# An attention and FFN layer on eight cores: the prologue's orders on all engines rewritten

## The chip, the cores and the metric

One Trainium2 chip, all eight NeuronCores. Each core computes one batch element of the layer by itself; nothing is exchanged between cores. The metric is the device time of the slowest core, in microseconds. Engines are named as in the profile: PE is TensorE, DVE is VectorE, ACT is ScalarE, POOL is GpSimd, SP is SyncE; SP and POOL issue most DMAs.

## The reference

For each batch element, x of 2048 x 2048:

```
n = layernorm(x)
q = rmsnorm(n @ wq) per head (16 heads of 128);   latent = n @ w_kv_down   (512 wide)
v = latent @ wv;   k = concat(latent @ w_k_rope, latent @ w_k_nope) per head
rope on the first 64 of q and of k;   k = rmsnorm(k)
x = x + softmax(causal(q k^T / sqrt(128))) v @ wo
x = x + gelu(0.1 * clip(round(10 * (layernorm(x) @ W1^T)), -32768, 32767)) @ W2^T
```

## The kernel before, in words

Tokens are cut into 16 tiles of 128, heads into four groups g of four. The whole program is written out by hand for each engine; engines meet through semaphores. Matmuls take bf16. Three stages follow each other: a prologue (slots -18 to -1), which norms all of x and projects what head group 0 needs; attention in 288 slots (n = 0 and up), with the projections of groups 1 to 3 and the first output projections laid between; then the rest of the output projection and the FFN in four token blocks.

In the prologue a slot s belongs to tile c = s + 18. A tile's path is:

- SP loads x (`load_x`, L534) into one of four buffers xa (two from tile 12 on). Tile 4 waits for the fourth quarter of wkv, tile 5 for the second of wq.
- VectorE: `stats(k)` (L767 to L773); GpSimd: `ln_pow(k)` (L644), 1/sqrt of the variance; VectorE: `shift(k)` (L780); ScalarE: `apply(k)` (L1048) writes the normed tile lna in bf16.
- TensorE: `ln_t(k)` transposes it into banks 0 and 1 (L1126, L1132). ScalarE copies the first half to lb (L1072, semaphore s_lEa), VectorE's `ln_copy` (L785, s_lEb) the second.
- TensorE projects pieces listed in PROJ and PIECES: L (latent, 64 matmuls of 128 columns, L1152), Q (16 of 512, L1159), K and V (4 of 512 each, L1180, L1186, from latT). Each piece goes to a bank of a ring of five (2 to 6), and `bank_free(e)` waits until the bank's former piece has been copied out.
- ScalarE's `evac(e)` copies L to latT (L1055), and for Q and K writes squares to sqf (L1062), of which there is one, so it waits for the reduction of the piece before (s_sq), and the bf16 copy tok (L1066). VectorE's `v_copy` (L857) copies V.
- VectorE's `reduce_rope(m)` (L821 to L839) reduces the squares and, where ON_DVE holds (all Q, and K tiles 13 and 15), does the rope; GpSimd's `root(m)` (L664) takes the power; `norm(m)` (L846, L848) on VectorE or `key_rope` and `key_norm` (L653 to L672) on GpSimd finish it.
- TensorE's `trans` (L1211) transposes tok through bank 7, each transpose waiting until VectorE's `t_out` (L869 for qT, L873 for kT) has emptied the one before (s_TE). TSLOT and T_AT give the slot of each.

Tiles 0 to 3 are done together: four `ln_t`, then latents by quarters of wkv (p = 0 to 3) over the four tiles, then Q by quarters of wq. From slot -14 (c = 4) a slot is: ln_t(c + 1), L and Q of tile c, the transposes that are due, K and V of tile c - 4. K and V of tiles 12 to 15 come in slots -2 and -1. VectorE's slot is in this order: ln_copy(c + 1), shift(c + 2), V copies, reductions, ropes and norms of the slot before (RED), stats(c + 3), then RED_LATE (the Q of tiles 0 to 3, and K12 and K14), then all t_out of the slot. ScalarE's is: first_half(c + 1), apply(c + 2), then the copies of the slot's pieces. GpSimd issues the weights' casting DMAs (L609) after x1 has arrived, and from slot -12 to -5 two casts of FFN weights a slot (L615).

`tables()` (L790 to L809) makes the cosine and sine tables and the bound for the exponent from small loads on SP's queue; before the change it stands behind stats(3). `exp_bias()` (L813, L815) follows stats(5). The attention's `score(n)` is L1254 (L1251 for halves), `weigh(h)` L1283.

Of the kernel before, what the change touches and what calls it, by code (L numbers as in the profile page):

```python
# [10 lines left out]
AF = mybir.ActivationFunctionType  # L11
# [116 lines left out]

SIZE = {"L": 16, "Q": 16, "K": 4, "V": 4, "W": 16}
# [3 lines left out]
def plan():  # L133
# [87 lines left out]
VIDX = {e: i for i, e in enumerate([e for e in range(len(PROJ)) if PROJ[e][0] == "V"])}  # L221
ON_DVE = [PROJ[e][0] == "Q" or (PROJ[e][1] == 0 and PROJ[e][2] in (13, 15)) for e in NT]
# [5 lines left out]
RED, RED_LATE, NORM, TSLOT = {}, {}, {}, {}  # L228
for _m, _e in enumerate(NT):
    _k, _g, _t, _s = PROJ[_e]  # L230
    if _s == -15:
        RED_LATE.setdefault(-15, []).append(_m)
        NORM.setdefault(-14, []).append(_m)
        TSLOT[_m] = -14 if _t < 2 else -13
        continue
    if _s in (-2, -1) and _t in (12, 14):
        RED_LATE.setdefault(_s, []).append(_m)
        TSLOT[_m] = {12: 0, 14: 1}[_t]
        continue
    RED.setdefault(_s + 1, []).append(_m)  # L240
    if _s <= -3:
        NORM.setdefault(_s + 1, []).append(_m)
        TSLOT[_m] = _s + 1
    elif _s < 0:
        NORM.setdefault(_s + 2 if ON_DVE[_m] else _s + 1, []).append(_m)
        TSLOT[_m] = {12: 0, 13: 1, 14: 1, 15: 2}[_t]
# [36 lines left out]
_k = 0  # L283
# [55 lines left out]
def build_nc():  # L339
# [111 lines left out]
    with contextlib.ExitStack() as stk:  # L451
# [53 lines left out]
        s_tk = sem("s_tk")  # L505
        s_vE = sem("s_vE")
# [25 lines left out]
        def sync_prog(sy):  # L532
# [74 lines left out]
        def gpsimd_prog(g):  # L607
# [23 lines left out]
            g.wait_ge(d_xa[1], 16)  # L631
            for p in range(4):
                load_cast(wkv[:, 4 * p:4 * p + 4, :], wkv_h[:, 4 * p:4 * p + 4, :], d_kv[p])
            for p in range(4):
                load_cast(wqa[:, 4 * p:4 * p + 4, :], wq_h[0, :, 4 * p:4 * p + 4, :], d_q0[p])
            load_cast(wk, wk_h[0], d_wk[0])
            load_cast(wv, wv_h[0], d_wv[0])
            g.memset(vt[:, :, :, 128:129], 1.0).then_inc(s_cst, 1)

            def ln_pow(k):  # L640
                g.wait_ge(s_st, k + 1)
                if k >= 2:
                    g.wait_ge(s_ln, k - 1)
                g.tensor_tensor(rr[k % 2], ve[k % 2], half[:, 0:1], OP.pow).then_inc(s_rr, 1)  # L644

# [30 lines left out]
            for s in range(P0 - 3, END):  # L676
                c = s - P0
                if s == P0 + 1:
                    g.wait_ge(d_sm, 64)
                    g.memset(qwc[0:32, :], 1.0).then_inc(s_cst, 1)  # L680
                    g.wait_ge(s_bnd, 1)
                    g.tensor_tensor(brt, bnd, posh, OP.pow).then_inc(s_brt, 1)
# [8 lines left out]
                for m in RED_LATE.get(s, []):  # L691
                    if not ON_DVE[m]:
                        key_rope(m)
                    root(m)
                    if not ON_DVE[m]:
                        key_norm(m)
# [46 lines left out]
        def vector_prog(v):  # L743
# [192 lines left out]
            for s in range(P0 - 3, 0):  # L936
                c = s - P0
                if 0 <= c + 1 < 16:
                    ln_copy(c + 1)
                if 0 <= c + 2 < 16:  # L940
                    shift(c + 2)
                for e in ENDED.get(s - 1, []):
                    if PROJ[e][0] == "V":
                        v_copy(e)
                for m in RED.get(s, []):
                    reduce_rope(m)
                    if ON_DVE[m] and s < -1:
                        norm(m)
                if 0 <= c + 3 < 16:
                    stats(c + 3)  # L950
                if c == 0:
                    tables()
                if c == 2:
                    exp_bias()
                    v.wait_ge(s_cst, 3)
                for m in RED_LATE.get(s, []):
                    reduce_rope(m)
                    if ON_DVE[m]:
                        norm(m)
                for kind, a, b in T_AT.get(s, []):  # L960
                    t_out(kind, a, b)

            for n in range(0, END):
# [7 lines left out]
                for e in ENDED.get(n - 1, []):  # L971
                    if PROJ[e][0] == "V":
                        v_copy(e)
# [65 lines left out]
        def scalar_prog(s):  # L1039
# [29 lines left out]
            for c in range(-3, 18):  # L1069
                if 0 <= c + 1 < 16:  # L1070
                    s.wait_ge(s_lT, 2 * (c + 1) + 1)
                    s.activation(view(lb, (c + 1) * 2048, [[1, 1024]]), bankh[0], AF.Copy  # L1072
                                 ).then_inc(s_lEa, 1)
                if 0 <= c + 2 < 16:
                    apply(c + 2)
                for e in ENDED.get(c + P0, []):
                    if PROJ[e][0] in "LQK":
                        evac(e)
# [41 lines left out]
        def tensor_prog(t):  # L1120
# [15 lines left out]
            def bank_free(e):  # L1136
# [5 lines left out]
                elif kind == "V":  # L1142
                    t.wait_ge(s_vE, VIDX[PREV[e]] + 1)
# [82 lines left out]
            def score(n):  # L1226
# [5 lines left out]
                else:  # L1232
                    for b in (2, 3):
# [3 lines left out]
                        elif kind == "V":  # L1237
                            t.wait_ge(s_vE, VIDX[LAST_P0[b]] + 1)
# [19 lines left out]
            def weigh(h):  # L1258
# [5 lines left out]
                if h == 0:  # L1264
# [4 lines left out]
                    elif kind == "V":  # L1269
                        t.wait_ge(s_vE, VIDX[LAST_P0[4]] + 1)  # L1270
                    else:
                        t.wait_ge(s_tk, MIDX[LAST_P0[4]] + 1)
                for n4 in (2 * h, 2 * h + 1):
# [4 lines left out]
                    if hh == 0 and qq == 7:  # L1278
                        t.wait_ge(s_vE, VIDX[EIDX["V", g, kt]] + 1)
# [21 lines left out]
            ln_t(4)  # L1301
            for p in range(4):
                t.wait_ge(d_q0[p], 16)
# [183 lines left out]
```

## Time and profile before

| | us |
|---|---|
| median of 3 runs | 2950.34 |
| lowest, highest | 2947.33, 3068.84 |
| the profiled execution | 2948.99 |
| its spans, fastest and slowest core | 2929.0, 2947.4 |
| TensorE busy on the slowest core | 2769.0 |

The profile is one execution of the slowest core, core 7. Busy time is the sum of the instructions' own durations; a row's start counts from the core's first instruction, and idle time before an instruction names what released it. The granted clock is TensorE's, as a share of full speed (1.00 is 2.4 GHz, 0.50 is 1.2 GHz). Some matmul records can be missing.

### The profile page before, as it was taken

How to read it: one execution, taken by the hardware profiler on the slowest of the kernel's cores; microseconds unless marked ns; L12 is line 12 of the kernel's file. 1: busy time of each engine (PE TensorE's matmuls, PEld its weight loads, DVE VectorE, ACT ScalarE, POOL GpSimd, SP SyncE). 2: the span in 40 equal slices, each digit the busy share in tenths (PEclk: the TensorE clock that was granted, in tenths of full speed). 3: DMA queues.
4: the chain of work that ended last, by engine and by line, in shares of the span. 5: the costliest groups of instructions: out<-in, count | busy, mean ns of one | idle time of the engine just before them, and what ended most of it. 6: DMA issues, size and time to landing. Idle time of an engine off the chain costs nothing.

```text
span 2947.4 us, 46109 instructions; the slowest of 8 cores (2929.0 to 2947.4 us)
## 1 busy us (share of the span) xinstructions
PE 2769.0 (94%) x16384; PEld 1430.9 (49%) x16384; DVE 955.6 (32%) x2227; ACT 689.2 (23%) x869; POOL 411.2 (14%) x717
## 2 busy tenths in 40 slices
PE   3898999999899759999999999999999999999999
PEld 3564666656565324444444444444444444444444
DVE  4564575665635224333000333000333000333000
ACT  2333665666564101211000111000111000111000
POOL 1244464554600100000000000000000000000000
PEclk9887999999999979999999999999999999999999
DMA  8285845565997986645565445565545565445562
GB/s 206 70 127 73 101 80 87 94 95 87 147 146 151 140 155 205 209 152 169 179 195 173 161 153 169 179 195 174 160 153 169 179 196 173 160 153 168 179 196 90
DMA packets 114619, 445.63 MB, mean 151 GB/s; under 512 B 13792, under 2 KB 20192, under 8 KB 106208
## 3 DMA queue, kind: packets, MB, share of 16 engines
q1 hardware_dynamic: 90432, 335.72, 36.3%
q0 software_dynamic: 14752, 90.19, 22.6%
q10 hardware_dynamic: 9216, 16.78, 1.5%
q8 instruction: 141, 2.31, 0.3%
q14 instruction: 78, 0.64, 0.1%
HBM read 499.25 MB, written 100.66 MB: 204 GB/s over the span
## 4 chain that ended last, share of the span: by engine, by line
PE 83%; DMA 6%; DVE 3%; issue 3%; POOL 2%; DVEq 2%; ACT 1%; POOLq 0%; SPq 0%; ACTq 0%
PE b L1415 15%; PE sp L1415 15%; PE b L1387 15%; PE sp L1387 15%; PE b L1159 5%; PE b L1283 3%; DMA x2s<-xd 3%; PE sp L1254 3%; PE sp L1367 3%; PE b L1196 2%; DVEq L822 1%; POOL rs L664 1%; PE b L1186 1%; DMA xd<-x 1%; PE b L1211 1%
## 5 line engine op out<-in xcount | busy, mean ns | idle before, releaser
L1100 ACT ACTIVATE act<-t 128x512 bf16<-128x512 f32 x256 | 161.0, 629 | 1382.3 <-DVE t L1019 1382.3
L1415 PE MATMUL b<-wr,act 128*128 128x512 bf16 x2048 | 443.3, 379 | 0.0
L1415 PE MATMUL sp<-wr,act 128*128 128x512 bf16 x2048 | 443.3, 379 | 0.0
L1387 PE MATMUL sp<-ln2T,wr 128*128 128x512 bf16 x2048 | 442.5, 379 | 0.0
L1387 PE MATMUL b<-ln2T,wr 128*128 128x512 bf16 x2048 | 442.4, 379 | 0.0
L1087 ACT ACTIVATE pt<-sp,nb 128x1024 bf16<-128x1024 f32 (+2 forms) x288 | 306.1, 1067 | 224.5 <-PE sp L1254 207.6
L1415 PEld LDWEIGHTS b<-wr,act 128*128 128x128 bf16 x2048 | 200.4, 98 | 241.6
L1387 PEld LDWEIGHTS b<-ln2T,wr 128*128 128x128 bf16 x2048 | 200.4, 98 | 241.6
L1415 PEld LDWEIGHTS sp<-wr,act 128*128 128x128 bf16 x2048 | 200.4, 98 | 241.6
L1387 PEld LDWEIGHTS sp<-ln2T,wr 128*128 128x128 bf16 x2048 | 200.4, 98 | 241.4
L1283 PE MATMUL b<-vt,pt 128*128 128x129 bf16 x2176 | 173.9, 221 | 13.8 <-DVE avt L897 11.8
L1283 PEld LDWEIGHTS b<-vt,pt 128*128 128x128 bf16 x2176 | 146.9, 98 | 81.4 <-issue 25.0
L664 POOL TENSOR_TENSOR rs<-se,half 128x4 f32<-128x4 f32 x128 | 140.0, 1094 | 308.7 <-DVE se L823 308.7
L1014 DVE TENSOR_SCALAR t<-b 128x512 f32<-128x512 f32 x128 | 88.6, 692 | 278.3 <-PE b L1387 278.3
L1014 DVE TENSOR_SCALAR t<-sp 128x512 f32<-128x512 f32 x128 | 88.5, 692 | 275.4 <-PE sp L1387 275.4
L1159 PE MATMUL b<-wqa,lb 128*128 128x512 bf16 x672 | 168.8, 389 | 2.7 <-DVE vt L857 2.7
L1036 DVE TENSOR_TENSOR xr<-b,xr 128x512 f32<-128x512 f32 x32 | 22.1, 692 | 418.8 <-PE b L1415 418.8
L1036 DVE TENSOR_TENSOR xr<-sp,xr 128x512 f32<-128x512 f32 x32 | 22.1, 692 | 418.8 <-PE sp L1415 418.8
L1367 PE MATMUL sp<-lb,qT 128*128 128x512 bf16 x396 | 95.8, 394 | 50.5 <-DVE xd L915 50.5
L1019 DVE TENSOR_SCALAR t<-t 128x512 f32<-128x512 f32 x256 | 109.4, 427 | 43.2 <-issue 43.0
L1254 PE MATMUL sp<-qT,kT 128*128 128x256 bf16 x768 | 120.9, 275 | 0.2
L1062 ACT ACTIVATE sqf<-b 128x512 f32<-128x512 f32 x117 | 69.8, 596 | 115.5 <-DVE ss L821 67.7
(153 smaller groups left out, 2297.6 us busy)
## 6 DMA issues: line engine op xcount, KB each, us to landing
wr<-w1b SPq DMA_DIRECT2D x256, 512.0 KB, 3.3
wr<-w2b SPq DMA_DIRECT2D x256, 512.0 KB, 3.5
w1b<-w1p POOLq DMA_DIRECT2D x64, 512.0 KB, 6.8
w2b<-w2p POOLq DMA_DIRECT2D x64, 512.0 KB, 17.6
xa<-x SPq DMA_DIRECT2D x16, 1024.0 KB, 7.4
xd<-x SPq DMA_DIRECT2D x16, 1024.0 KB, 11.9
x2s<-xd SPq DMA_DIRECT2D x16, 1024.0 KB, 8.8
xr<-x2s SPq DMA_DIRECT2D x64, 256.0 KB, 4.6
```

What stands on the lines that cost most here:

```text
L664: g.tensor_tensor(rs[m % 4], se[m % 4], half, OP.pow).then_inc(s_rs, 1)
L1014: v.tensor_scalar(t1[k % 2], bank[4 * (tb % 2) + fc % 4], M32, -M32, OP.add, OP.add).then_inc(s_f1a, 1)
L1019: v.tensor_scalar(t2[k % 2], t1[k % 2], 32767.0, -32768.0, OP.min, OP.max).then_inc(s_f1b, 1)
L1062: s.activation(view(sqf, 0, [[1, 512]]), bank[BANK[e]], AF.Square).then_inc(s_sqr, 1)
L1087: s.activation(pt[n % 3][:, lo:hi], pair[n % 2][:, lo:hi], AF.Exp, bias=nb, scale=ROOT_DK).then_inc(s_exp, 1)
L1100: s.activation(act[:, fc, :], t2[fc % 2], AF.Gelu_apprx_tanh, scale=0.1).then_inc(s_gel, 1)
L1159: return t.matmul(bank[BANK[e]], lb[:, tc, dc, :], (wqb if g == 1 else wqa)[:, dc, :], start=(dc == 0), stop=(dc == 15))
L1254: mm = t.matmul(o[:, p * 256:p * 256 + 256], key, q_block(4 * g + hh, 2 * qq, 2), start=True, stop=True)
L1283: mm = t.matmul(bank[4][:, qc * 129:qc * 129 + 129], pt[n % 3][:, at:at + 128], vt[:, kt, hh, :], start=(first and qc == qcs[0]), stop=(fi ...
L1367: mm = t.matmul(bank[wi % 4], q_block(h, c, 1), wo_of(dq, h), start=(h == 0), stop=(h == 15))
L1387: mm = t.matmul(bank[4 * (tb % 2) + fc % 4], wt[:, dc * 128:(dc + 1) * 128], ln2T[:, dc, (3 - tb) * 512:(4 - tb) * 512], start=(dc == 0), ...
L1415: return t.matmul(bank[b0 + tcl], act[:, fc, tcl * 128:(tcl + 1) * 128], wt[:, fs * 512:(fs + 1) * 512], start=(fc == 0), stop=(fc == 63))
```

## The change

- *Plan.* Slots c = 13, 14 and 15 take two K tiles each (9 and 10, 11 and 12, 13 and 14); slot -2 holds K15, V12, V13, slot -1 V14, V15. ON_DVE holds for K tiles 10, 12 and 14. K13 is transposed in slot -2, K14 in slot -1, K15 in slot 1.
- *Banks.* The pieces of slots -2 and -1 go on in the ring of five; the alternation of banks 5 and 6 begins with slot 0.
- *V copies* of the prologue move to ScalarE, with a semaphore of their own (s_vA).
- *GpSimd.* ln_pow(0) ahead of the DMAs of wkv (and in place of the wait for x1), ln_pow(1) ahead of wq's, ln_pow(2) ahead of wk's and wv's.
- *SP.* x6 waits for the fourth quarter of wq.
- *VectorE.* The first tiles' order is written out: the tables and exp_bias behind ln_copy(3); Q of tiles 0 to 3 two by two around ln_copy(5) and stats(6). In a slot: shift, reductions and norms, ln_copy, the first t_out, stats, the other t_out.
- *ScalarE.* apply(k + 1) ahead of first_half(k) for k = 0 to 3; in a slot the copy of L first, then first_half and apply, then the others.
- *TensorE.* The latents' first quarter waits tile by tile for lb; ln_t(4) goes ahead of the last quarter of Q; in a slot ln_t(c + 1) stands behind L, and one transpose behind each piece.

```
+P0_KEYS = {c: ([c - 4] if c < 13 else [2 * c - 17, 2 * c - 16]) for c in range(4, 16)}
...
-        add_piece(c - 18, "K", 0, c - 4, 0, 4, 4)
+        for t in P0_KEYS[c]:
+            add_piece(c - 18, "K", 0, t, 0, 4, 4)
         add_piece(c - 18, "V", 0, c - 4, 0, 4, 4)
-    for t in (12, 14):
-        for kind in "KV":
-            for j in range(2):
-                add_piece(-2 if t == 12 else -1, kind, 0, t + j, 0, 4, 4)
+    add_piece(-2, "K", 0, 15, 0, 4, 4)
+    for t in range(12, 16):
+        add_piece(-2 if t < 14 else -1, "V", 0, t, 0, 4, 4)
...
-    if _s >= -2:
+    if _s >= 0:
         BANK.append(5 + _att % 2)
...
+    if _s < 0:
+        TSLOT[_m] = {13: -2, 14: -1, 15: 1}.get(_t, _s + 1) if _k == "K" else _s + 1
...
+                if c == 6:
+                    sy.wait_ge(d_q0[3], 16)
                 sy.wait_ge(s_ln, XPREV[c] + 1)
                 load_x(c)
...
-            g.wait_ge(d_xa[1], 16)
+            ln_pow(0)
             for p in range(4):
                 load_cast(wkv[:, 4 * p:4 * p + 4, :], wkv_h[:, 4 * p:4 * p + 4, :], d_kv[p])
+            ln_pow(1)
             for p in range(4):
                 load_cast(wqa[:, 4 * p:4 * p + 4, :], wq_h[0, :, 4 * p:4 * p + 4, :], d_q0[p])
+            ln_pow(2)
             load_cast(wk, wk_h[0], d_wk[0])
             load_cast(wv, wv_h[0], d_wv[0])
+            ln_pow(3)
...
+            for k in range(4):
+                stats(k)
+                shift(k)
+                if k >= 1:
+                    ln_copy(k - 1)
+            ln_copy(3)
+            tables()
+            exp_bias()
+            stats(4)
+            shift(4)
+            ln_copy(4)
+            stats(5)
+            shift(5)
+            v.wait_ge(s_cst, 3)
+            for m in RED_LATE[:2]:
+                reduce_rope(m)
+                norm(m)
+            ln_copy(5)
+            stats(6)
+            for m in RED_LATE[2:]:
+                reduce_rope(m)
+                norm(m)
+            for s in range(-14, 0):
                 c = s - P0
-                if 0 <= c + 1 < 16:
-                    ln_copy(c + 1)
-                if 0 <= c + 2 < 16:
+                if c + 2 < 16:
                     shift(c + 2)
-                for e in ENDED.get(s - 1, []):
-                    if PROJ[e][0] == "V":
-                        v_copy(e)
                 for m in RED.get(s, []):
                     reduce_rope(m)
                     if ON_DVE[m]:
                         norm(m)
-                for kind, a, b in T_AT.get(s, []):
+                if 5 < c + 1 < 16:
+                    ln_copy(c + 1)
+                evs = T_AT.get(s, [])
+                for kind, a, b in evs[:1]:
+                    t_out(kind, a, b)
+                if c + 3 < 16:
+                    stats(c + 3)
+                for kind, a, b in evs[1:]:
                     t_out(kind, a, b)
...
+                elif kind == "V":
+                    s.activation(vt[:, t, :, 0:128],
+                                 view(bank[BANK[e]], 0, [[128, 4], [1, 128]]), AF.Copy
+                                 ).then_inc(s_vA, 1)
...
+            apply(0)
+            for k in range(4):
+                apply(k + 1)
+                first_half(k)
+            for e in ENDED[-15][:4]:
+                evac(e)
+            first_half(4)
+            apply(5)
+            for e in ENDED[-15][4:]:
+                evac(e)
+            for c in range(4, 18):
+                for j, e in enumerate(ENDED.get(c + P0, [])):
+                    evac(e)
+                    if j == 0 and c + 1 < 16:
+                        first_half(c + 1)
+                        if c + 2 < 16:
+                            apply(c + 2)
...
-            for c in range(4):
-                t.wait_ge(s_lEa, c + 1)
-                t.wait_ge(s_lEb, c + 1)
             for p in range(4):
                 t.wait_ge(d_kv[p], 16)
                 for c in range(4):
+                    if p == 0:
+                        t.wait_ge(s_lEa, c + 1)
+                        t.wait_ge(s_lEb, c + 1)
...
-            ln_t(4)
             for p in range(4):
+                if p == 3:
+                    ln_t(4)
                 t.wait_ge(d_q0[p], 16)
...
-                if c + 1 < 16:
-                    ln_t(c + 1)
-                ps = PIECES[s]
+                ps, evs = PIECES[s], T_AT.get(s, [])
                 for j, (e, lo, hi) in enumerate(ps):
                     piece(e, lo, hi)
-                    if j == 1:
-                        for kind, a, b in T_AT.get(s, []):
-                            trans(kind, a, b)
+                    if j == 0 and c + 1 < 16:
+                        ln_t(c + 1)
+                    if j < len(evs):
+                        trans(*evs[j])
```

## Rows read from the trace of the kernel before

**Rows 1.** The page: its first line and the clock of the 40 slices.

```profile
span 2947.4 us, 46109 instructions; the slowest of 8 cores (2929.0 to 2947.4 us)
...
PE   3898999999899759999999999999999999999999
...
PEclk9887999999999979999999999999999999999999
```

**Rows 2.** The slowest core's span and granted clock.

```profile
core 7: 2947.4 us, clock 0.974
```

**Rows 3.** TensorE's waits, 0 to 330 us: total, times, longest.

```profile
PE sp L1126 <- ACT lna L1048: 36.4, 4, 19.9
PE b L1211 <- DVE qT L869: 20.8, 14, 7.2
```

**Rows 4.** The critical chain, 0 to 340 us: start, us, what.

```profile
12.88 21.99 DMA wkv<-wkvp
35.01 11.10 DMA xa<-x
```

**Rows 5.** ScalarE's timeline: start, us, line, tile, idle before and releaser.

```profile
43.13 1.02 ACT L1072 ACTIVATE lb<-sp 128x1024 bf16<-128x1024 bf16 x1 [1.36 <-PE sp L1126]
50.89 2.09 ACT L1048 ACTIVATE lna<-xa,nm,rr 128x2048 bf16<-128x2048 f32 x1 [6.74 <-DVE nm L780]
```

**Rows 6.** VectorE's timeline.

```profile
35.58 0.29 DVE L794 TENSOR_SCALAR ck<-tb_a 128x256 f32<-128x256 f32 x1 [3.78 <-DMA kwb<-kwr]
...
84.93 0.69 DVE L821 TENSOR_REDUCE ss<-sqf 128x4 f32<-128x512 f32 x1 [12.85 <-ACT sqf L1062]
...
88.02 0.68 DVE L821 TENSOR_REDUCE ss<-sqf 128x4 f32<-128x512 f32 x1
...
153.11 0.69 DVE L857 CAST vt<-b 128x512 bf16<-128x512 f32 x1
...
158.02 2.47 DVE L767 BATCH_NORM_STATS2 bn<-xa 128x6 f32<-128x512 f32 x4
```

**Rows 7.** TensorE's timeline on core 7.

```profile
50.20 3.57 PE L1152 MATMUL sp<-lb,wkv 128*128 128x128 bf16 x32 [6.31 <-DVE lb L785]
...
67.14 0.61 PE L1126 MATMUL sp<-ident,lna 128*128 128x128 bf16 x8
...
71.93 2.69 PE L1159 MATMUL sp<-wqa,lb 128*128 128x512 bf16 x8 [2.87 <-ACT latT L1055]
...
86.56 0.61 PE L1126 MATMUL sp<-ident,lna 128*128 128x128 bf16 x8
...
102.06 0.59 PE L1211 MATMUL b<-ident,tok 128*128 128x128 bf16 x4 [7.19 <-DVE qT L869]
...
137.94 0.70 PE L1126 MATMUL sp<-ident,lna 128*128 128x128 bf16 x8
...
161.84 0.42 PE L1211 MATMUL b<-ident,tok 128*128 128x128 bf16 x4 [0.85 <-DVE qT L869]
...
243.61 4.38 PE L1152 MATMUL b<-lb,wkv 128*128 128x128 bf16 x64
...
263.87 0.58 PE L1211 MATMUL b<-ident,tok 128*128 128x128 bf16 x4 [2.88 <-POOL tok L672]
...
273.44 0.70 PE L1254 MATMUL sp<-qT,kT 128*128 128x256 bf16 x4
...
284.10 0.86 PE L1283 MATMUL b<-vt,pt 128*128 128x129 bf16 x8
```

**Rows 8.** TensorE's timeline on core 3.

```profile
150.01 3.62 PE L1159 MATMUL sp<-wqa,lb 128*128 128x512 bf16 x16
...
156.10 0.38 PE L1211 MATMUL b<-ident,tok 128*128 128x128 bf16 x4 [2.25 <-DVE qT L869]
```

**Rows 9.** Busy us by engine, clock, DMA share, 150 to 200: core 7, core 3.

```profile
150.00:200.00 50.00, 47.45 (x437) 32.59 (x436) 32.81 (x80) 21.11 (x26) 24.41 (x41) 0.81 0.74 103
150.00:200.00 50.00, 40.93 (x370) 25.78 (x367) 31.29 (x75) 20.96 (x26) 25.29 (x44) 0.91 0.54 117
```

More of the change, by code:

```diff
@@ L220 @@
 MIDX = {e: m for m, e in enumerate(NT)}
-VIDX = {e: i for i, e in enumerate([e for e in range(len(PROJ)) if PROJ[e][0] == "V"])}
-ON_DVE = [PROJ[e][0] == "Q" or (PROJ[e][1] == 0 and PROJ[e][2] in (13, 15)) for e in NT]
+V_EARLY = [e for e in range(len(PROJ)) if PROJ[e][0] == "V" and PROJ[e][3] < 0]
+V_LATE = [e for e in range(len(PROJ)) if PROJ[e][0] == "V" and PROJ[e][3] >= 0]
+VIDX = {e: i for i, e in enumerate(V_EARLY)}
+VIDX.update({e: i for i, e in enumerate(V_LATE)})
+ON_DVE = [PROJ[e][0] == "Q" or (PROJ[e][1] == 0 and PROJ[e][2] in (10, 12, 14)) for e in NT]
 RANK = []
@@ L227 @@
     _c[ON_DVE[_m]] += 1
-RED, RED_LATE, NORM, TSLOT = {}, {}, {}, {}
+RED, RED_LATE, NORM, TSLOT = {}, [], {}, {}
 for _m, _e in enumerate(NT):
@@ L231 @@
     if _s == -15:
-        RED_LATE.setdefault(-15, []).append(_m)
-        NORM.setdefault(-14, []).append(_m)
+        RED_LATE.append(_m)
         TSLOT[_m] = -14 if _t < 2 else -13
         continue
[L236 to L239, printed above, removed]
     RED.setdefault(_s + 1, []).append(_m)
[L241 to L246, printed above, removed]
+    if _s < 0:
+        TSLOT[_m] = {13: -2, 14: -1, 15: 1}.get(_t, _s + 1) if _k == "K" else _s + 1
     else:
@@ L505, in build_nc @@
         s_tk = sem("s_tk")
+        s_vA = sem("s_vA")
         s_vE = sem("s_vE")
@@ L630, in gpsimd_prog @@
                             base=0, channel_multiplier=-1).then_inc(s_cst, 1)
-            g.wait_ge(d_xa[1], 16)
[L632 to L638, printed above, removed]
             def ln_pow(k):
@@ L644, in ln_pow @@
                 g.tensor_tensor(rr[k % 2], ve[k % 2], half[:, 0:1], OP.pow).then_inc(s_rr, 1)
+            ln_pow(0)
+            for p in range(4):
+                load_cast(wkv[:, 4 * p:4 * p + 4, :], wkv_h[:, 4 * p:4 * p + 4, :], d_kv[p])
+            ln_pow(1)
+            for p in range(4):
+                load_cast(wqa[:, 4 * p:4 * p + 4, :], wq_h[0, :, 4 * p:4 * p + 4, :], d_q0[p])
+            ln_pow(2)
+            load_cast(wk, wk_h[0], d_wk[0])
+            load_cast(wv, wv_h[0], d_wv[0])
+            ln_pow(3)
+            g.memset(vt[:, :, :, 128:129], 1.0).then_inc(s_cst, 1)
             def key_rope(m):
@@ L674, in key_norm @@
                                 ).then_inc(s_ng, 1)
-            for s in range(P0 - 3, END):
-                c = s - P0
[L678 to L682, printed above, removed]
+            g.wait_ge(d_sm, 64)
+            g.memset(qwc[0:32, :], 1.0).then_inc(s_cst, 1)
+            g.wait_ge(s_bnd, 1)
+            g.tensor_tensor(brt, bnd, posh, OP.pow).then_inc(s_brt, 1)
+            ln_pow(4)
+            ln_pow(5)
+            for m in RED_LATE[:2]:
+                root(m)
+            ln_pow(6)
+            for m in RED_LATE[2:]:
+                root(m)
+            for s in range(-14, END):
+                c = s - P0
                 for m in RED.get(s, []):
@@ L690, in gpsimd_prog @@
                     ln_pow(c + 3)
[L691 to L696, printed above, removed]
                 if s == -4:
@@ L934, in shift2 @@
                                        OP.mult, OP.mult).then_inc(s_n2, 1)
-            for s in range(P0 - 3, 0):
+            for k in range(4):
[12 more added lines that the diff above has]
+            v.wait_ge(s_cst, 3)
+            for m in RED_LATE[:2]:
+                reduce_rope(m)
+                norm(m)
+            ln_copy(5)
+            stats(6)
+            for m in RED_LATE[2:]:
+                reduce_rope(m)
+                norm(m)
+            for s in range(-14, 0):
                 c = s - P0
-                if 0 <= c + 1 < 16:
-                    ln_copy(c + 1)
-                if 0 <= c + 2 < 16:
+                if c + 2 < 16:
                     shift(c + 2)
-                for e in ENDED.get(s - 1, []):
-                    if PROJ[e][0] == "V":
-                        v_copy(e)
                 for m in RED.get(s, []):
[L946 to L956, printed above, removed]
                     reduce_rope(m)
@@ L971, in vector_prog @@
                 for e in ENDED.get(n - 1, []):
-                    if PROJ[e][0] == "V":
+                    if PROJ[e][0] == "V" and PROJ[e][3] >= 0:
                         v_copy(e)
@@ L1067, in evac, with first_half @@
                                  ).then_inc(s_tk, 1)
[L1069 to L1078, printed above, removed]
+            def first_half(k):
+                s.wait_ge(s_lT, 2 * k + 1)
+                s.activation(view(lb, k * 2048, [[1, 1024]]), bankh[0], AF.Copy
+                             ).then_inc(s_lEa, 1)
+            apply(0)
[15 more added lines that the diff above has]
+                            apply(c + 2)
             s.wait_ge(s_nb, 1)
@@ L1142, in bank_free @@
                 elif kind == "V":
-                    t.wait_ge(s_vE, VIDX[PREV[e]] + 1)
+                    t.wait_ge(s_vA if slot < 0 else s_vE, VIDX[PREV[e]] + 1)
                 elif kind == "W":
@@ L1269, in weigh @@
                     elif kind == "V":
-                        t.wait_ge(s_vE, VIDX[LAST_P0[4]] + 1)
+                        t.wait_ge(s_vA, VIDX[LAST_P0[4]] + 1)
                     else:
```

5 lines of the change are left out of this document (3 added, 2 removed).

## The prediction

> **What bounds the kernel now.** I read the page first, then the cores, then TensorE's waits, the critical chain, and the prologue's timelines engine by engine. The page shows TensorE busy in 94% of the span: digits of 9 nearly everywhere, with gaps in the first slice and around slice 14, and a granted clock below full in slices 1 to 3 [rows 1]. So a microsecond that TensorE gets back in the prologue moves all that follows. The diff touches nothing behind attention slot 0 but banks, so I look at the prologue, which ends with the first scores at 273.44 us [rows 7]. Its waits: 36.4 us for normalised tiles (L1048), 20.8 us for qT copies on VectorE (L869) [rows 3], and smaller ones at its end.
>
> The front of the chain is bound by transfers: wkv lands at 34.9, x4 is issued at 35.01 and lands at 46.1 [rows 4]. VectorE's stats(4) waits for it and ln_copy(3) stands behind, so the latents start at 50.20, released by L785 [rows 7]. The middle (slots of 13.2 us: (243.61 - 137.94)/8 [rows 7]) is a loop through two engines. TensorE's ln_t releases VectorE's whole slot (ln_copy, shift, V copy, Q rope and norm, K reduction, stats, qT copy), and only the qT copy lets TensorE go on with the second transpose, K, V and the next ln_t. The row of 161.84 shows it: 0.85 us idle for L869. Core 3 waits 2.25 us in its place [rows 8]. Two clocks lie behind this: core 7 is granted 0.81 in 150 to 200 us, core 3 0.91 [rows 9], and both slots last 13 to 14 us. So a slower TensorE clock costs little now: it only uses up the wait.
>
> **The change, part by part**, on core 7, the slowest [rows 2]; its spans plus 1.6 us are the profiled execution's 2948.99, 1.4 under the median of 2950.34.
>
> *Front, up to the latents.* The tables (L794 waits 3.78 us for kwb, until 35.58 [rows 6]) move behind ln_copy(3), so tiles 0 to 3 no longer queue behind them: at about 5 us a tile from 10.5 on (stats about 3 us [rows 6], apply 2.09 [rows 5], transposes and copies beside them) VectorE has tile 3 copied by about 30. But ScalarE's new order is apply(k + 1), then first_half(k): first_half(3) now stands behind apply(4), which waits for x4. Before, it ran at 43.13 and apply(4) at 50.89 [rows 5]. The x4 path keeps its length: wkv is issued about 0.6 us earlier (behind ln_pow(0) at 10.5, not x1's arrival), so apply(4) ends at 52.2, first_half(3) at 53.2, and TensorE takes c = 3 at 53.4, 3.2 us later than 50.20. In exchange three of the 16 (quarter, tile) blocks, 0.89 us each (8 pairs of them in 50.20 to 67.14, the first two at half clock), are done beforehand. Latents end at 53.4 + 11.6 + 2.6 of slow clock = 67.6, against 67.14: nothing gained. Both ends: 3 us better if x4 comes early, 3 worse if the early blocks bring nothing.
>
> *Q of tiles 0 to 3.* ScalarE now copies the latents at once, since first_half(4) and apply(5) no longer stand ahead; the 2.87 us wait at 71.93 goes, and the slow clock behind it [rows 7]. 64 matmuls at 0.216 and ln_t(4) of 0.9 in the middle: 67.6 + 14.7 = 82.3, against 86.56. Gain 4.3; bounds 2 to 5.
>
> *Slots of c = 4 to 6.* ln_copy(4) waits for ln_t(4) at 79, stats(5) and shift(5) follow, apply(5) ends near 85.4, and only then ScalarE copies Q0. VectorE takes 3.1 us a Q (84.93 to 88.02 [rows 6]): Q0 is normed at 89.1, Q1 at 92.2. Then come ln_copy(5), stats(6), Q2 and Q3, shift(6), and only then the first qT copy: 92.2 + 0.7 + 3.0 + 6.2 + 0.6 = 102.7. The transpose of Q1 waits for it until 102.9, against 102.06 before [rows 7]: the 4.3 us are lost again. From there it pays: slot c = 4 (K0 and V0 still to do, 3.6 us at half clock) ends at 106.9, and with one transpose behind each piece slot 5 is L 3.6, ln_t 0.9, Q 3.45, K 0.9, V 0.9 and four transposes at 0.3: 11.3; slot 6 has 10.3. I add 0.6 for slow clock behind the stall: slot c = 7 starts at 129.1, against 137.94. Gain 8.8; bounds 2 (stalls for the norms as now) and 14.
>
> *Eight slots, c = 7 to 14.* The transpose of Q is now due behind L and ln_t, some 5 us after its norm chain starts (3.1), and the qT copy comes ahead of stats: the loop is open. VectorE's slot is about 8.8 us without the V copy (0.69 [rows 6]), ScalarE's about 7, and both lie beside TensorE. With TensorE at 0.81 a slot is 13.2 - 0.94 = 12.2; two of the eight take a second K tile (1.0 + 0.34): 6 x 12.2 + 2 x 13.6 = 100.4, against 105.7. Gain 5.3. At full clock L is 3.57, Q 3.45 [rows 8], a slot 10.1 and one with two K 11.3: 83.2, gain 22.5. V copies on ScalarE cost 16 times about 0.6 there, hidden in its 58% idle (21.1 us busy in 50 [rows 9]); without that cover V's bank would be late by at most 0.6. POOL's added roots (1.1 each) hide likewise.
>
> *Last three slots.* Before 273.44 - 243.61 = 29.8, with four K chains at the end (263.87 waits 2.88 for GpSimd's norm [rows 7]). After, at 0.81: slot -3 of 12.5 (it holds two K), K15, then a wait of about 1 us for the norm of Q15; the transpose of K13 waits for the copy of Q15, which stands behind K14's reduction on VectorE: about 3 us; with two V each side 23.3. Gain 6.5; at full clock 20.3, gain 9.5. Bounds 2 and 12.
>
> *First attention slots.* 273.44 to 284.10 (first weighing) holds some 6.5 us of work [rows 7]; three late K transposes become one. Gain 3.5; bounds 0 and 6. The banks of the last pieces (ring instead of 5 and 6) are free five pieces later: no wait, at most 1 us.
>
> *Transfers.* x6 now waits for the last quarter of wq; it is needed near 93 and lands by 62. In the slots one x tile and two casts are issued as before; x14 is issued behind apply(12) and needed 8.5 us later at full clock, 10 at 0.81.
>
> Sum at core 7's present clock: 0 + 8.8 + 5.3 + 6.5 + 3.5 = 24.1 (the 4.3 is in the 8.8). 2948.99 - 24 = **2925 us**.
>
> *A rule against the change.* The rows give core 7 a clock of 0.81, about 1.95 of 2.4 GHz, over 50 us, and core 3 a mixture averaging 0.91 [rows 9]. The Trainium skill, "TensorE: Matmul & The Clock Gate", section "Seeing it yourself", tells of a third state at 13/16 in which a peak-current limit holds all cores of a die while several run dense matmuls. By it the denser prologue would put every core at 0.81, and the state would last as long as the load: see the third rival. The trace agrees on the level, not on the load, since all later slices stand at 9 (90% or more) [rows 1].
>
> **The rivals.**
> 1. *Full clock on all cores* (0.27). For: the idle gaps and so half-clock stretches go, and three slices later clock and load are both at 9 [rows 1]. Against: core 7 keeps 0.81 over eight slots, stalls or not. Price on core 7: 8.8 + 22.5 + 9.5 + 4.5 = 45, 2904; then a core that is late for other reasons ends last, about 2906.
> 2. *The loop closes elsewhere* (0.17): VectorE's queue holds TensorE in other places, or x tiles land late. DMA is busy for 0.74 of 50 us on core 7 [rows 9], 9.8 us of a 13.2 us slot, so at 10.1 a slot it is nearly full. Of the 24 us only the end's 6.5 and some 3 at the front remain: 2939.
> 3. *Slower* (0.05): the limit of 0.81 goes on into attention. Each microsecond of it costs 1/0.81 - 1 = 0.23 us, so it decides from 24/0.23 = 104 us beyond the first scores; over the whole attention of about 650 us it is 150 - 24 = 126 us more, 3075. Against: slices from 4 on show 9 with TensorE at 9 [rows 1].
> 4. *It does nothing* (0.03): the stretch around slice 14 absorbs the gain. Against: its transfers are issued relative to TensorE's progress, so they move too: 2949.
>
> **How the numbers follow.** My forecast has 0.48. Range: rival 1 at its low end less 2 us for other errors, 2902, and rival 2 plus some, 2942; outside lie rivals 3 and 4 and the tails, together under 0.2. A measurement here can tell about 2%, 59 us. Faster by more would need below 2891, 14 us beyond even rival 1: 0.03. Slower by more than 2% only by rival 3 in its long form: 0.02. Within 2%: 0.95.
>
> **What would show it.** First c = 3 latent at 53 to 54, released by ScalarE's L1072 line and not by VectorE; Q starting without a wait; transpose of Q1 near 103; no wait for qT in slots 7 to 14, each 12.2 at 0.81 or 10.1 at full clock; first scores near 253 (0.81) or 232 (full). It is wrong if the slots keep 13 us, if any core's first scores come after 262, or if a gain there doesn't reach the end.

## The result and the profile after

The changed kernel takes 2927.65 us (median of 4 runs, 2924.49 to 2929.67). Its ratio to the kernel before, from executions side by side, is 0.9927, with a 95% interval of 0.9903 to 0.9951. It is faster by 0.7%, and the interval leaves no doubt of the sign. The forecast was 2925. In some executions of either kernel the four cores of one die have a lower mean clock, down to 0.81, and take up to 17% longer; the ratios are worked out without them.

The page's first line, TensorE's row and its clock, of the changed kernel:

```profile
span 2925.8 us, 46108 instructions; the slowest of 8 cores (2915.4 to 2925.8 us)
...
PE   4888989999899579999999999999999999999999
...
PEclk8999999999999789999999999999999999999999
```

In the prologue's slices, 1 to 3 (74 to 295 us), 898 and a clock of 887 [rows 1] became 888 and 999. The slowest core is now core 4, not core 7. So single cores are a poor measure here, and I use means over all eight, worked out from each core's own first scores and span. The first scores (L1254, now L1284) come at 252.0 us instead of 269.7, 17.7 earlier. The mean span falls from 2938.2 to 2920.3, 17.9 less. What the prologue gained at the first scores reached the end. By the first weighing the mean core had gained another 4.3 us, which the spans do not show, and no run here tells where they went. Mean spans of one kernel differ between executions and chips (2920.3 here, 2913.8 for the same kernel in a0 below), so differences of a few us between runs on different chips tell nothing; where runs lie apart, I compare each with the kernel before on its own chip.

TensorE's waits in 0 to 300 us, core 4 (total, times, longest):

```profile
PE b L1182 <- ACT lb L1089: 20.8, 1, 20.8
PE b L1241 <- DVE tok L849: 14.6, 4, 10.4
PE b L1241 <- DVE qT L870: 14.3, 4, 8.2
PE sp L1156 <- ACT lna L1062: 13.4, 2, 13.0
```

The many short waits for qT of [rows 3] (14 times) are down to four. The long ones are of three kinds: the latents', the second transpose's and one behind VectorE's norm. The latents' wait is not a new one: it stands where the front waited before (9.46 us ahead of the fourth ln_t and 6.31 ahead of the latents on core 7). Each has its place in TensorE's timeline, core 4 (start, us, line, tile, count, idle before and releaser):

```profile
55.39 1.86 PE L1182 MATMUL b<-lb,wkv 128*128 128x128 bf16 x16 [20.75 <-ACT lb L1089]
...
69.59 1.03 PE L1189 MATMUL b<-wqa,lb 128*128 128x512 bf16 x4
...
105.51 0.58 PE L1241 MATMUL b<-ident,tok 128*128 128x128 bf16 x4 [8.19 <-DVE qT L870]
...
130.16 3.74 PE L1182 MATMUL sp<-lb,wkv 128*128 128x128 bf16 x64
...
140.25 3.74 PE L1182 MATMUL b<-lb,wkv 128*128 128x128 bf16 x64
...
157.37 0.33 PE L1241 MATMUL b<-ident,tok 128*128 128x128 bf16 x3 [2.28 <-issue]
...
198.11 0.58 PE L1241 MATMUL b<-ident,tok 128*128 128x128 bf16 x4 [10.35 <-DVE tok L849]
...
228.03 3.74 PE L1182 MATMUL b<-lb,wkv 128*128 128x128 bf16 x64
...
242.19 0.38 PE L1241 MATMUL b<-ident,tok 128*128 128x128 bf16 x4 [1.43 <-DVE tok L849]
...
248.49 0.58 PE L1241 MATMUL b<-ident,tok 128*128 128x128 bf16 x4 [4.94 <-DVE qT L870]
...
253.23 0.60 PE L1284 MATMUL sp<-qT,kT 128*128 128x256 bf16 x4
...
258.98 0.62 PE L1313 MATMUL b<-vt,pt 128*128 128x129 bf16 x8
```

Read from the top: the latents stop for 20.75 us and go on when ScalarE has copied tile 3, and Q follows them without a wait. The second transpose waits 8.19 us. From 130.16 a slot takes 10.09 us (140.25 - 130.16) with no wait at all, where it was 13.2 [rows 7]. At 157.37 TensorE stops for 2.28 us between two matmuls of one transpose, and the profile names no releaser; that slot takes 12.5 us. Then come 10.35 us behind VectorE's norm at 198, and 4.94 near the end. The first weighing follows the first scores by 5.75 us, instead of 10.66.

What held VectorE at 198 stands in its own timeline, core 4:

```profile
178.38 0.47 DVE L870 TENSOR_SCALAR qT<-b,qwc 128x512 bf16<-128x512 bf16 x1
190.21 2.47 DVE L768 BATCH_NORM_STATS2 bn<-xa 128x6 f32<-128x512 f32 x4 [11.36 <-DMA xa<-x]
```

It is stats(14), waiting for x14. The load was issued at 170.3, and the answer for the tile xa over that stretch gives its time to landing:

```profile
L530 SPq DMA_DIRECT2D xa<-x x1: 328/328/328, 170.3 to 170.3; - x1
...
DMA to landing us min/median/max: 19.8/19.8/19.8
```

In the kernel before, loads issued at 131 to 198 us landed in 5.1 to 5.9. The windows show why (last four columns: GpSimd's busy us and count, clock, DMA share, GB/s), core 4:

```profile
130.00:170.00 40.00, 37.72 (x433) 27.62 (x432) 29.95 (x76) 23.27 (x30) 25.70 (x43) 1.00 1.03 145
```

The DMA engines are busy for 1.03 of the time. The same core has 0.69 over these 40 us in the kernel before, where a slot takes 13.2 us: the casts are two a slot in both, and the slots are shorter. Of the time, the casts' queue alone takes 85%:

```profile
q0 software_dynamic: 212, 3.74, 85.4%
```

The load before x14, issued at 137.6, took 20.3 us too, but its tile was not needed so soon.

### The profile page after: what moved, and what is told of

Read it like the earlier page. It is cut to its first block, busy times and chain, and to the rows that moved or that the text cites. A ratio compares the mean times of both kernels' runs of the same rounds, so it can differ in the third digit from the quotient of the medians.

```text
span 2925.8 us, 46108 instructions; the slowest of 8 cores (2915.4 to 2925.8 us)
## 1 busy us (share of the span) xinstructions
PE 2746.3 (94%) x16384; PEld 1421.3 (49%) x16384; DVE 950.0 (32%) x2217; ACT 698.8 (24%) x885; POOL 409.6 (14%) x711
## 4 chain that ended last, share of the span: by engine, by line
PE 83%; DMA 5%; issue 3%; POOL 2%; DVE 2%; another core or an unknown queue 2%; DVEq 2%; ACT 1%; SPq 0%; POOLq 0%; ACTq 0%
PE b L1446 15%; PE sp L1418 15%; PE sp L1446 15%; PE b L1418 15%; PE b L1189 6%; PE b L1313 3%; DMA x2s<-xd 3%; PE sp L1284 3%; PE b L1226 2%; PE sp L1398 2%; POOL rs L665 1%; DMA xa<-x 1%; PE b L1182 1%; PE b L1216 1%
## 5 line engine op out<-in xcount | busy, mean ns | idle before, releaser
L1313 PE MATMUL b<-vt,pt 128*128 128x129 bf16 x2176 | 174.9, 222 | 11.3 <-DVE avt L898 11.0
L1189 PE MATMUL b<-wqa,lb 128*128 128x512 bf16 x640 | 157.2, 381 | 2.8 <-DVE vt L858 2.8
L1284 PE MATMUL sp<-qT,kT 128*128 128x256 bf16 x768 | 120.4, 274 | 0.1
L1241 PE MATMUL b<-ident,tok 128*128 128x128 bf16 x512 | 50.6, 221 | 47.4 <-DVE tok L849 20.8
## 6 DMA issues: line engine op xcount, KB each, us to landing
xa<-x SPq DMA_DIRECT2D x16, 1024.0 KB, 11.7
xd<-x SPq DMA_DIRECT2D x16, 1024.0 KB, 13.5
```

The source lines that it names most:

```text
L1189: return t.matmul(bank[BANK[e]], lb[:, tc, dc, :], (wqb if g == 1 else wqa)[:, dc, :], start=(dc == 0), stop=(dc == 15))
L1284: mm = t.matmul(o[:, p * 256:p * 256 + 256], key, q_block(4 * g + hh, 2 * qq, 2), start=True, stop=True)
L1313: mm = t.matmul(bank[4][:, qc * 129:qc * 129 + 129], pt[n % 3][:, at:at + 128], vt[:, kt, hh, :], start=(first and qc == qcs[0]), stop=(fi ...
```

## The experiments

All are edits of the changed kernel, and their ratios are to the kernel before. All edits keep the whole computation.

**a0, the changed kernel as it is.**

> The changed kernel as it is, as the standard for the runs beside it. Both theories: 0.993 of the kernel before (0.990 to 0.995), first scores at 252 us on the mean of the cores (before: 270), one wait of VectorE for an x tile of 10 to 12 us near 180 us on most cores.

Measured: 0.9931 (0.9904 to 0.9957); first scores at 248.8 on the mean, mean span 2913.8. VectorE's wait for an x tile ranged from 3.0 to 11.9 us over the cores, four of them at 5.3 or less, so the long wait was on half the cores and not on most. So this wait alone moves the first scores by some 9 us between cores and executions, and first scores of kernels that have it are good to about 3 us.

**e1, the casts apart.**

```diff
-for _s in range(-12, -4):
-    for _ in range(2):
+for _s in range(-12, 0):
+    for _ in range(1 if _s < -4 else 2):
```

> Same change, but the 16 casts of FFN weights in the prologue go one a slot in slots -12 to -5 and two a slot in -4 to -1, instead of two a slot in -12 to -5. Theory (the casts fill the DMA engines once a slot takes 10 us, so x14 lands 20 us after its issue instead of 6): the wait for x14 falls from 11 to under 3 us, first scores come 8 to 10 us earlier (242 to 244), the whole 0.990 of before. Rival (x14 is late because of its buffer and SP's order): the wait stays at 10 or more, the time is that of the changed kernel.

Measured: 0.9912 (0.9883 to 0.9940). No core waits for an x tile any more, and the first scores come at 237.2, 11.6 us before those of a0, more than expected. The rival falls: buffers and SP's order were the same. From 130 to 170 us the DMA share is 0.49 and the x tiles land in 5.6 to 6.4 us (cores 0 and 4). The wait for x14, 7.6 us on the mean of a0's cores, is not all that went. In the changed kernel every core has a stall of 1.2 to 2.9 us at 155 to 167 us like the one at 157.37 above, and in a0 seven of eight (1.6 to 3.4 us). In e1, and in e9, e11 and e12 below, which also take one cast a slot there, no core has one of 0.8 us or more. So it belongs to the price of the casts; what TensorE lacked in it no run shows.

But the mean span is 2911.0, only 2.8 less. TensorE's waits behind 250 us, core 0, show where the rest went:

```profile
PE b L1210 <- DMA wk<-wkp: 8.5, 1, 8.5
```

The wait is 4.9 to 8.9 us on the eight cores, and there is none in a0. The eight casts that I had put into slots -4 to -1 stood ahead of group 1's wk in the same queue. The cause of the wait was right, and the price was moved, not removed.

**e9, the eight casts in attention.**

```diff
-    for _ in range(2):
-        CAST.setdefault(_s, []).append(_k)
-        _k += 1
+    CAST.setdefault(_s, []).append(_k)
+    _k += 1
...
-        CAST.setdefault(_s, []).append(_k)
-        _k += 1
+        for _ in range(2 if _s in range(22, 107, 12) else 1):
+            CAST.setdefault(_s, []).append(_k)
+            _k += 1
```

> Same change, but one cast of FFN weights a slot in slots -12 to -5, and the other eight beside others in attention slots 22, 34, ... 106. Theory (e1's gain of 11 us at the first scores was lost to the casts that it put ahead of wk of group 1, a wait of 8.5 us at L1210): neither the x14 wait nor the wk wait is there, first scores at 237 as in e1, the whole 9 to 11 us under the changed kernel, 0.989 to 0.990 of before. Rival (what the prologue gains the transfers of 960 to 1105 us take back): as e1, 0.991 to 0.992.

Measured: 0.9883 (0.9798 to 0.9968); an interval too wide to part the two by itself. Six cores behave as the theory says: neither wait, first scores at 238.0, and a mean span of 2904.4, 9.4 under a0's. (e9 ran on another chip than a0. Over all executions behind the ratios and all cores, e9's mean span is 32.2 us under the kernel before on its chip, a0's 24.3.) The other two, cores 0 and 1, have their first scores at 256.8 and end at 2932.6 and 2927.0. Their windows name the reason, core 0 first, then core 2:

```profile
120.00:200.00 80.00, 80.00 (x754) 56.02 (x752) 53.60 (x136) 42.25 (x54) 41.37 (x68) 0.81 0.52 93
...
280.00:320.00 40.00, 38.69 (x341) 25.33 (x340) 22.73 (x69) 26.53 (x34) 20.89 (x33) 1.00 1.08 127
```

```profile
120.00:200.00 80.00, 79.58 (x867) 56.85 (x873) 61.04 (x155) 49.93 (x66) 48.61 (x80) 1.00 0.49 107
```

Core 0 is busy without a gap at a granted clock of 0.81 and back at 1.00 after 280 us, core 2 at 1.00 all through. On cores 0 and 1 a slot takes 12.08 us, on the others 10.09. Of the Trainium skill, the page "TensorE: Matmul & The Clock Gate", section "Seeing it yourself", tells of such a state at 13/16. By that section it holds a whole die; in this trace it held two cores of four.

**e2, ScalarE's first half ahead of the next tile's apply.**

```diff
             for k in range(4):
-                apply(k + 1)
                 first_half(k)
+                apply(k + 1)
```

> Same change, but ScalarE keeps first_half(k) ahead of apply(k + 1) for tiles 0 to 3. Theory (the 18 to 21 us wait of the latents at 34 us is first_half(3) standing behind apply(4), that is behind x4): the wait goes, latents end near 48, Q of tiles 0 to 3 is then bound by the last quarter of wq and ends near 60 instead of 84, and first scores come 15 to 24 us earlier (228 to 237); the whole 0.985 to 0.988 of before. Rival (the x tiles and weights set the pace of the front whatever the order): latents start earlier but the slots behind wait for x5 to x8, first scores come less than 8 us earlier.

Measured: 0.9885 (0.9866 to 0.9904), first scores at 235.5, 13.3 before a0, mean span 2900.0, 13.8 less. TensorE's timeline, core 6:

```profile
30.26 3.44 PE L1182 MATMUL sp<-lb,wkv 128*128 128x128 bf16 x32
...
46.04 1.03 PE L1189 MATMUL b<-wqa,lb 128*128 128x512 bf16 x4
51.41 3.57 PE L1189 MATMUL sp<-wqa,lb 128*128 128x512 bf16 x8 [4.34 <-ACT latT L1069]
...
63.78 0.61 PE L1156 MATMUL sp<-ident,lna 128*128 128x128 bf16 x8
```

The 20 us wait is gone and the latents run through from 30.26 to 46, which refutes the rival. The size was at the theory's edge, with Q ending at 68.1 (67.0 to 71.8 over the cores) instead of 60. The copies of the latents still stand behind apply(4) (4.34 us), and the matmuls behind that gap are slow: 8 take 3.57 us where they take 1.89 later. So a swap of two lines adds some 13.5 us (0.9885 against 0.9931) to the 20 us of the whole change.

**e3, the first qT copy earlier.**

```diff
             for m in RED_LATE[:2]:
                 reduce_rope(m)
                 norm(m)
+            for kind, a, b in T_AT[-14][:1]:
+                t_out(kind, a, b)
             ln_copy(5)
...
-                for kind, a, b in evs[:1]:
+                for kind, a, b in evs[:1] if s > -14 else []:
```

> Same change, but VectorE copies out Q0's transpose right behind the norm of Q1 instead of behind ln_copy(5), stats(6), Q2, Q3 and shift(6). Theory (the 8 us wait of TensorE at 97 to 105 us is that copy standing behind them): the wait falls to under 1 us, ln_t(6) comes 6 to 8 us earlier (105 instead of 112), first scores 6 to 8 us earlier unless x14 takes it back. Rival (the pieces behind need Q3's bank and tile 6 anyway): ln_t(6) gains less than 2 us.

Measured: 0.9919 (0.9891 to 0.9947), first scores at 252.4. The wait went, so it was that copy, and ln_t(6) came at 105.5 to 107.7 instead of a0's 109.8 to 112.7. That is 4.6 us earlier on the mean, under the 6 to 8 expected. But ln_t(7) came at 121.8 to 124.8 against 120.9 to 123.9, so all of it was given back one slot later. TensorE's waits in 60 to 125 us, core 2, show them dealt out anew:

```profile
PE b L1184 <- ACT lb L1091: 4.6, 1, 4.6
PE b L1243 <- DVE qT L870: 4.1, 2, 2.2
```

VectorE worked from 88 to 120 us without a gap above 1.7: five Q norms, a K reduction and three stats among it. So its work looks like the bound in that stretch. That is read from the trace; no run took work off VectorE in this stretch.

**e4, V copies on VectorE.**

```diff
-                    s.activation(vt[:, t, :, 0:128],
-                                 view(bank[BANK[e]], 0, [[128, 4], [1, 128]]), AF.Copy
-                                 ).then_inc(s_vA, 1)
...
+                for e in ENDED.get(s - 1, []):
+                    if PROJ[e][0] == "V":
+                        v_copy(e)
                 for m in RED.get(s, []):
```

v_copy signals s_vA in the prologue, and the last V pieces are copied in the first attention slot.

> Same change, but the prologue's V copies stay on VectorE, ahead of the reductions as before. Theory (VectorE has 2 us of slack in a 10.1 us slot once the loop is open): slots stay at 10.1 us, first scores within 1 us apart from the x14 wait, the whole as the changed kernel. Rival (moving V off VectorE is what shortened the slots): slots of 10.8 or more, first scores 5 us or more later.

Measured: 0.9938 (0.9901 to 0.9974), first scores at 259.7. Both were half right: the slots came out as the theory says, the first scores as the rival says. Against a0 they are 10.9 later, against e3, on the same chip, 7.3. The whole lost less: e4's mean span is 17.4 us under the kernel before on its chip, a0's 24.3. Most slots stay at 10.1 to 10.5, so the V copy isn't what shortened them. But from the latent of tile 15 to the first scores it takes 30.4 us (30.0 to 30.7) instead of 25.6, and the slots with two K tiles wait more. Core 5's timeline has, in that stretch:

```profile
227.58 0.38 PE L1242 MATMUL b<-ident,tok 128*128 128x128 bf16 x4 [2.73 <-DVE qT L870]
...
241.60 0.38 PE L1242 MATMUL b<-ident,tok 128*128 128x128 bf16 x4 [2.13 <-DVE qT L870]
...
249.48 0.38 PE L1242 MATMUL b<-ident,tok 128*128 128x128 bf16 x4 [3.47 <-DVE tok L849]
```

VectorE has slack in the slots with one K tile and none in those with two, where a second norm of 3 us is added. The V copies are needed off VectorE there.

**e5, ln_t ahead of L again.**

```diff
+                if c + 1 < 16:
+                    ln_t(c + 1)
                 for j, (e, lo, hi) in enumerate(ps):
                     piece(e, lo, hi)
-                    if j == 0 and c + 1 < 16:
-                        ln_t(c + 1)
```

> Same change, but TensorE's slot has ln_t(c + 1) ahead of L again, as before the change; one transpose still stands behind each piece. Theory (what opens the loop is that the Q transpose comes late enough after the norm, and qT's copy ahead of stats): most of the gain stays, a slot takes 10 to 11 us and waits under 1 us for the norm, first scores within 4 us of the changed kernel. Rival (the loop was closed by ln_t's place, ahead of L): slots go back to about 13 us, first scores 18 us later (270), the whole 1.000 of before.

Measured: 0.9928 (0.9903 to 0.9953), first scores at 250.5, slots of 10.09. The rival falls: ln_t's place in TensorE's slot is worth nothing here. TensorE's timeline, core 5, shows one slot:

```profile
129.07 3.74 PE L1182 MATMUL sp<-lb,wkv 128*128 128x128 bf16 x64
...
139.16 3.74 PE L1182 MATMUL b<-lb,wkv 128*128 128x128 bf16 x64
```

**e10, VectorE's old order too.**

```diff
                 c = s - P0
+                if 5 < c + 1 < 16:
+                    ln_copy(c + 1)
                 if c + 2 < 16:
                     shift(c + 2)
...
-                for kind, a, b in evs[:1]:
-                    t_out(kind, a, b)
                 if c + 3 < 16:
                     stats(c + 3)
-                for kind, a, b in evs[1:]:
+                for kind, a, b in evs:
```

and TensorE as in e5.

> Same change, but VectorE's slot is in its old order (ln_copy, shift, reductions and norms, stats, then every qT and kT copy) and TensorE has ln_t(c + 1) ahead of L, as in the kernel before; V copies on ScalarE and one transpose behind each piece stay. Theory (the loop was ln_t, VectorE's whole slot, qT copy, second transpose, K and V, next ln_t): it closes again, without the V copy at 11 to 12.5 us a slot, with a wait of TensorE for qT of 1 to 2 us in each; first scores 4 to 10 us later than the changed kernel less what the x14 wait gives back. Rival (one transpose behind each piece alone opened it): slots of 10.1.

Measured: 0.9953 (0.9917 to 0.9988), slots of 12.0 at a granted clock of 1.00 (core 5), first scores at 260.5, 11.7 behind a0 with no wait for x14 on any core. That is more than the 4 to 10 expected. In each slot TensorE waits 0.6 us for qT, less than the 1 to 2 expected, and 0.9 for the norm. TensorE's timeline, core 5:

```profile
153.86 0.38 PE L1239 MATMUL b<-ident,tok 128*128 128x128 bf16 x4 [0.88 <-DVE tok L849]
...
158.31 0.38 PE L1239 MATMUL b<-ident,tok 128*128 128x128 bf16 x4 [0.62 <-DVE qT L870]
...
161.33 3.74 PE L1180 MATMUL b<-lb,wkv 128*128 128x128 bf16 x64
...
173.37 3.74 PE L1180 MATMUL b<-lb,wkv 128*128 128x128 bf16 x64
```

With e5 beside it, this is the cleanest pair: the same TensorE order, and VectorE's alone makes 10.09 or 12.0. Against the kernel before on their own chips, the mean spans are 23.3 us lower in e5 and 13.1 in e10. The loop ran through VectorE's order, and closes again with it. Two things stay open. The edit moves both ln_copy and the qT copy, and no run parts the two. And 12.0 is not yet the 13.2 of the kernel before: the other 1.2 us of a slot belong to parts of the change that this edit keeps, such as the V copies on ScalarE and one transpose behind each piece, and no run takes them apart. It also shows the other side of e1: with slots of 12.0 the same casts leave x14 in time (DMA share 0.76 to 0.88 from 130 to 170 us, x tiles landing in 4.9 to 6.8, cores 0 and 4).

**e7, the end of the prologue.**

```diff
+                evs = T_AT.get(s, [])
                 for m in RED.get(s, []):
+                    if s == -2 and PROJ[NT[m]][2] == 14:
+                        for kind, a, b in evs:
+                            t_out(kind, a, b)
                     reduce_rope(m)
                     if ON_DVE[m]:
                         norm(m)
+                if s == -2:
+                    evs = []
...
-                evs = T_AT.get(s, [])
```

> Same change, but in slot -2 VectorE copies out the transposes of Q15 and K13 ahead of K14's reduction, rope and norm. Theory (TensorE's 4.9 us wait ahead of the transpose of K13 is Q15's copy standing behind K14): that wait falls under 2.5 us, the one for K14's norm grows by 1 to 2, and the stretch from the latent of tile 15 to the first scores, 25.2 us in the changed kernel, takes 22 to 24. Rival (GpSimd's norm of K13 sets it): the stretch keeps 25.

Measured in one execution, without a ratio: the stretch from the latent of tile 15 to the first scores takes 23.8 us (23.3 to 24.4), against 25.6 (25.2 to 26.0) in the changed kernel and 25.6 in a0. Core 7's waits now have 2.0 us for GpSimd's norm and 1.0 at most for qT. The theory holds, with a gain near its low end. The rival has its part: the wait for GpSimd's norm of K13 is now the longest there.

**e11 and e12, the parts together.** e11 is e9 with e2, e12 adds e7.

> e9 (eight casts moved into attention) and e2 (first_half ahead of apply) together. If the two stretches are independent: no x14 wait, first scores at 224 to 228 where the clock is full, the whole 10 to 13 us under e2: 0.984 to 0.986 of before. If the front's gain only brings x14's wait or the limited clock: 0.988 as e2 alone.

> e11 and e7 together: 1 to 3 us under e11 if e7's theory holds, as e11 if not; in both cases 0.983 to 0.987 of before.

Measured: e11 0.9869 (0.9826 to 0.9912), e12 0.9852 (0.9787 to 0.9917). Against a0's 0.9931 both are better by the middle values, and e11's interval hardly overlaps a0's. The first scores of six cores are at 225.6 and 223.3, where the gains of e9 (10.8) and e2 (13.3) taken from a0 give 224.7, so the stretches are independent up to there. The whole falls short: e11's ratio is above the 0.984 to 0.986 expected, its interval overlaps e2's (0.9866 to 0.9904), and its six cores' mean span is 2893.8, 6.2 us under e2's and not 10 to 13. In each, two neighbouring cores are granted 0.81 (2 and 3 in e11, 4 and 5 in e12), with first scores at 242.6 and 242.5. In e12 they end last. The cores of e12:

```profile
core 0: 2898.0 us, clock 0.984
core 1: 2891.8 us, clock 0.986
...
core 4: 2910.9 us, clock 0.976
core 5: 2916.9 us, clock 0.972
```

Some 19 us of the gain are lost at the first scores of the cores with the lower clock, and that is what the metric sees.

## Why the prediction came out as it did, point by point

- *The chances, a step that failed.* 0.95 was put on "within 2%", on the statement that a measurement can tell only 59 us. The interval here is 0.24% to each side, some 7 us, and the change of 0.7% stands clear of it. The forecast of 24 us less (0.8%) was a forecast of faster, and the chances should have said so.
- *The loop through VectorE.* Right, and the heart of it. e10 against e5 shows VectorE's order alone closing it for 1.9 of the 3.1 us a slot. The slots came out at 10.09 at full clock (10.1 forecast) and, where e9's cores 0 and 1 had 0.81, at 12.08 (12.2 forecast). In the kernel before, cores 0 to 5 waited 2.1 to 2.4 us for qT in a slot and cores 6 and 7, at 0.81, 0.85, in slots of the same 13.2 us: the slower clock used up the wait, as the prediction says. That the transpose of Q comes due behind L and ln_t was part of my reason; e5 shows that ln_t's place isn't needed for it.
- *The front.* The forecast for core 7 was c = 3 taken at 53.4 (53.82 measured), Q starting at 67.6 (67.80) and ending at 82.3 (82.51), the first L of slot c = 7 at 129.1 (128.39 measured). The terms named for slot 5 add up to 10.95 and not to 11.3; it took 11.23. ScalarE's first_half behind apply(4), found ahead of time in the order of two calls, is what e2 shows. The gain from VectorE's tables moving was nothing, as forecast. The second transpose was late as forecast (102.9; 103.71 on core 7).
- *The clock.* Another step that failed. The sum took 0.81 over the slots, because core 7 had it before; the profiled execution after has it on no core, although TensorE is busy for 29.5 to 30.0 of the 30 us from 120 to 150 on each. So the rule set against the change did not show here either. Eight slots were priced at 100.4 us and would have been 83.2 without waits, as rival 1 said; in e1 core 7 takes 83.4.
- *The transfers.* The third step that failed. "x14 is issued behind apply(12) and needed 8.5 us later at full clock" was counted as covered, from landings of 5 to 6 us. It landed after 19.8 on core 4. I had the share (9.8 us of DMA in a 10.1 us slot) in rival 2, and priced it as part of a failure, not as a term of the full-clock case. e1 shows its size, 11.6 us at the first scores, the stalls without a releaser among it.
- *The last three slots.* Forecast 23.3 at 0.81 and 20.3 at full clock; measured 25.6 at full clock, and 26.7 on e9's cores at 0.81. The term was mis-sized by 5 us at full clock and 3 at 0.81: the wait for Q15's copy behind K14 was seen at 3 and was 4.94, the slot of tile 15 waited about 1 us for qT, and the slow clock behind the gap was left out. e7 gives 1.8 back.
- *First attention slots.* Gain 3.5 forecast, 4.9 measured.
- *V copies on ScalarE.* Costed at nothing on both sides, which holds for slots with one K tile. In the others VectorE is full, which I missed: without the move the last stretch is 4.8 us longer (e4).
- *The sum.* On core 7, forecast and measured gains are these:

| stretch | forecast, us | measured, us |
|---|---|---|
| up to slot c = 7 | 8.8 | 9.55 |
| eight slots | 5.3 | 8.81 |
| last three slots | 6.5 | 4.27 |
| first attention slots | 3.5 | 4.91 |
| sum | 24.1 | 27.54 |
| core 7's span | 24 | 31.5 |

The eight slots are two misses that nearly cancel: a clock better than assumed (17.2 us) and waits that were not in the sum (13.5). What the span gained beyond the sum, 4 us, lies behind the first weighing and was not traced. The time of the whole is luck again: core 7 itself ended at 2915.9, 7.5 us before its forecast of 2923.4, and the slowest core is another one, core 4 at 2925.8. So 2927.65 is nearer to 2925 than the terms are to theirs.

What stays open: what puts cores at 0.81. It was cores 6 and 7 before, and 0 and 1, 2 and 3, 4 and 5 in the profiled executions of e9, e11 and e12; e1, which has slots as dense as e9's, had it on none. Nor is it always two: in one execution of e12 all four of cores 4 to 7 have a mean clock of 0.971 to 0.974, as low as the two in the profiled one. No run here varies its cause alone.

## What to carry to other kernels

When TensorE shows the same short wait in every round and a slower clock doesn't lengthen the round, look for a loop through another engine's order: follow one release all the way round, and move the copy that frees the shared buffer ahead of work that nobody waits for. When the loop is open, divide the DMA time of a round by the new round, and price the first load that must arrive within it. In a hand-written order, a call that waits for data still in flight holds up everything listed behind it; e2 is such a pair of lines and was worth 13 us at the first scores. How much of the loop's opening belongs to the one move, of the copy that frees the buffer, no run here has parted from the move of ln_copy beside it.

## What the hardware showed that was not expected

- Casts on GpSimd's queue lengthen a 1 MB load on SP's queue from 5 to 7 us to 12 to 22 once DMA is busy for 1.03 of the time in 10 us slots (cores 0, 4 and 7 of the changed kernel; 7.2 to 13.0 on four cores of a0); with one cast less a slot the wait is gone on all eight cores (e1).
- In the same stretch TensorE stops for 1.2 to 2.9 us between matmuls with no releaser, on all eight cores; it does not where the casts are one a slot (e1, e9, e11, e12).
- In the profiled executions the clock of 0.81 comes to two neighbouring cores and not to a die, holds from 100 to 145 us on and ends by 250 to 290, while all later work, as dense, is at 1.00 (1150 us and up).
